# Attention with routed experts: five routing batches, the key weights' fold on ScalarE, evictions ahead of activations, and late gates kept in the rows' place

**Trace summary.** One profiled execution on the slowest core, in us unless ns is written; L12 is line 12 of the kernel. 1 busy time (PEld: TensorE's weight loads), 2 busy tenths in 40 slices (PEclk: granted clock), 3 DMA queues, 4 the chain that ended last, 5 costly groups with the idle time before them and its releaser, 6 DMA issues.

```text
span 972.1 us, 18905 instructions
## 1 busy us (share of the span) xinstructions
PE 923.5 (95%) x7524; PEld 908.4 (93%) x7524; DVE 669.5 (69%) x867; ACT 627.0 (65%) x777; POOL 713.3 (73%) x430
## 2 busy tenths in 40 slices
PE   6898988898999999999999999999999999999977
PEld 5898978787999999999999999999999999999977
DVE  7768845432786767777777767676777776767775
ACT  2664334456567777676777777776767677767654
POOL 2776610062468989889898989898989898989832
PEclk9999989999999999999999999999999999999999
DMA  9876446675011111102010101010101011110101
GB/s 310 276 262 198 147 131 206 184 222 191 6 39 33 34 34 33 60 7 61 12 55 23 50 23 44 23 45 28 39 28 40 28 38 34 33 34 12 38 11 49
DMA packets 53863, 75.94 MB, mean 78 GB/s; under 512 B 6033, under 2 KB 35218, under 8 KB 53394
## 3 DMA queue, kind: packets, MB, share of 16 engines
q1 hardware_dynamic: 41728, 47.72, 16.1%
q0 software_dynamic: 6144, 16.79, 5.5%
q10 hardware_dynamic: 5906, 10.24, 2.8%
HBM read 39.60 MB, written 35.13 MB: 77 GB/s over the span
## 4 chain that ended last, share of the span: by engine, by line
PE 77%; ACT 6%; POOL 5%; issue 4%; DVE 4%; DMA 3%; ACTq 0%; SPq 0%; DVEq 0%
PE ps_s L741 35%; PE ps_o L1097 11%; PE ps_o L1099 11%; PE ps_o L1098 11%; POOL expert_rows_scratch L436 5%; PE ps_y L810 3%; DMA expert_out_scratch<-y_sb 1%; DMA x_all<-in_x 1%; PE ps_t L798 1%; ACT x_all L211 1%; ACT y_sb L855 1%; ACT ring L889 1%; DVE p_lo L1225 1%; ACT p_hi L1169 1%; PE ps_x L202 1%
## 5 line engine op out<-in xcount | busy, mean ns | idle before, releaser
L1284 POOL TENSOR_TENSOR p_lo<-ring,p_hi 128x1024 fp32r<-128x1024 f32 x118 | 283.3, 2401 | 92.2 <-ACT p_hi L1169 92.2
L741 PE MATMUL ps_s<-xq_hi,k_hi 128*128 128x256 f32 x1008 | 285.6, 283 | 1.7 <-issue 1.4
L741 PE MATMUL ps_s<-xq_hi,k_lo 128*128 128x256 f32 x1008 | 284.5, 282 | 0.0
L741 PE MATMUL ps_s<-xq_lo,k_hi 128*128 128x256 f32 x1008 | 284.5, 282 | 0.0
L1097 PE MATMUL ps_o<-vals,p_hi 128*128 128x258 f32 x960 | 273.5, 285 | 5.3 <-DVE p_lo L1225 3.0
L1099 PE MATMUL ps_o<-vals,p_lo 128*128 128x258 f32 x960 | 271.7, 283 | 0.0
L1098 PE MATMUL ps_o<-vals,p_hi 128*128 128x256 f32 x960 | 271.4, 283 | 0.0
L1276 POOL TENSOR_TENSOR ring<-ring,top_z 128x1024 f32<-128x1024 f32 x112 | 270.4, 2414 | 1.2
L769 DVE SCALAR_TENSOR_TENSOR ring<-ps_s,ring 128x1024 f32<-128x1024 f32 x126 | 153.9, 1222 | 116.9 <-ACT ps_s L751 116.9
L747 ACT ACTIVATE ring<-ps_s 128x1024 f32<-128x1024 f32 x126 | 129.5, 1028 | 102.2 <-PE ps_s L741 102.2
L1169 ACT CAST p_hi<-ring 128x1024 fp32r<-128x1024 f32 x128 | 134.3, 1049 | 93.6 <-PE ps_o L1099 90.6
(11 more groups left out here) (220 smaller groups left out, 1189.8 us busy)
## 6 DMA issues: line engine op xcount, KB each, us to landing
xr<-expert_rows_scratch SPq DMA_DIRECT2D x39, 256.0 KB, 3.0
expert_out_scratch<-y_sb ACTq DMA_DIRECT2D x39, 256.0 KB, 3.3
xn_t_scratch<-k_hi SPq DMA_DIRECT2D x16, 256.0 KB, 3.2
xn_t_scratch<-k_lo SPq DMA_DIRECT2D x16, 256.0 KB, 3.7
xq_hi<-xn_t_scratch SPq DMA_DIRECT2D x16, 256.0 KB, 2.7
xq_lo<-xn_t_scratch SPq DMA_DIRECT2D x16, 256.0 KB, 3.0
x_in<-in_x SPq DMA_DIRECT2D x32, 128.0 KB, 2.0
out_y<-x_in SPq DMA_DIRECT2D x32, 128.0 KB, 1.9
```

What stands on the lines that cost most here:

```text
L741: mm = nc.tensor.matmul(chunk_ps(s)[:, kt, :], left, right, start=n == 0, stop=n == 3 * KD - 1)
L1284: nc.gpsimd.tensor_tensor(p_lo[:, e % PBUF], ring[e % RING][:], p_hi[:, e % PBUF].bitcast(F32), ALU.subtract).then_inc(p_lo_done, 1)
```

**Old kernel.**

| | before |
|---|---|
| time, median of 3 (lowest to highest) | 973.32 us (973.26 to 975.97) |
| the profiled execution's own time | 974.05 us |
| its span | 972.1 us |
| TensorE busy | 923.5 us (95%) |
| VectorE busy | 669.5 us (69%) |
| ScalarE busy | 627.0 us (65%) |
| GpSimd busy | 713.3 us (73%) |
| TensorE's share of the chain that ended last | 77% |

**Task.**

```python
xn = layernorm(x)                                   # [1, 4096, 256]
q, k, v = xn @ Wq.T + bq, xn @ Wk.T + bk, xn @ Wv.T + bv
qk = q @ k.T                                        # [4096, 4096]
theta = 0.5 + 0.2 * sigmoid(qk) + 0.15 * tanh(qk) + 0.1 * relu(qk)
s = softmax(theta) @ v @ Wo.T + bo
gates = softmax(xn @ gate_w.T + gate_b)             # 8 experts
top_gates, top_idx = top_k(gates, 2)
sel = (xn @ expert_w[e].T + expert_b[e]) for the two experts of each row
g = silu(sum(sel * top_gates))
out = x + s * g
```

**Change tried.** Five routing batches (2, 2, 3, 4, 5 groups) take the place of four (2, 3, 5, 6), and the gate weights of the first batch are made one step earlier. The subtraction that folds the bias into query and key weights is done by ScalarE at steps 2 and 3, negated, and no longer by GpSimd between two batches of scatters. In the units, ScalarE evicts and stores the unit before ahead of its tangents and exponentials, and four exponentials in place of eight are done there, the other four in the main loop. The filler matmuls ahead of the first unit come after its table and are 12, not 16. For the last two blocks the scaled row and the tangent stay in the gathered row's own buffer, and tangent and gate come one and two steps later; the last block's transposes of the row maxima come one step later.

```diff
--- before.py
+++ after.py
@@ -28,7 +28,7 @@
 
 
 
-BATCHES = (2, 3, 5, 6)
+BATCHES = (2, 2, 3, 4, 5)
 BEND = [sum(BATCHES[:n + 1]) for n in range(len(BATCHES))]
 BT = max(BATCHES) * GT
 UT = 2
@@ -421,11 +421,7 @@
                 layer_norm_terms(pool, nc.gpsimd, Steps(pool, ln_steps[2]), 2)
                 for b, end in enumerate(BEND):
                     if b == 1:
-                        pool.wait_ge(small_in, 16)
-                        pool.wait_ge(qk_in, 32)
-                        less_first(nc.gpsimd, wq_f, wq_sb, 0)
-                        less_first(nc.gpsimd, wk_f, wk_sb, 1).then_inc(qk_folded, 1)
-                        pool.wait_ge(qk_folded, 1)
+                        pool.wait_ge(qk_folded, 2)
                         pool.wait_ge(v_product, 1)
                         pool.wait_ge(v_low, 1)
                         nc.gpsimd.memset(vals[:, :, D:D + 1].bitcast(F32), 1.0)
@@ -488,7 +484,7 @@
                     if f + 2 < NG:
                         xn_transposes(pe, f + 2)
                     if f == A_STEP:
-                        pe.wait_ge(qk_folded, 1)
+                        pe.wait_ge(qk_folded, 2)
                         for h in range(KD):
                             for k in range(KD):
                                 mm = nc.tensor.matmul(ps_a[:, h, :], wk_f[:, k, h * P:(h + 1) * P], wq_f[:, k, :],
@@ -518,6 +514,14 @@
                     act.wait_ge(st_stored[g], 32)
                     nc.scalar.copy(group(k_hi, g), ps_k(g)).then_inc(k_hi_done, 1)
 
+                def first_less(full, raw, col):
+
+                    act.wait_ge(small_in, 16)
+                    act.wait_ge(qk_in, 32)
+                    for k in range(KD):
+                        nc.scalar.activation(full[:, k, 1:], raw[:, k, 1:], ACT.Identity, scale=-1.0, bias=raw[:, k, 0:1])
+                    return nc.scalar.mul(full[:, :, 0:1], small_sb[:, :, E + col:E + col + 1], -1.0)
+
                 def expert_high(n):
                     k, half = EW_PARTS[n]
                     act.wait_ge(ew_diff, n + 1)
@@ -541,8 +545,8 @@
                         xn_high(act, f + 2)
                     if f + 3 < NG:
                         normalise(act, f + 3)
-                    if f == 10:
-                        act.wait_ge(qk_folded, 1)
+                    if f in (2, 3):
+                        first_less(*((wq_f, wq_sb, 0), (wk_f, wk_sb, 1))[f - 2]).then_inc(qk_folded, 1)
                     if f == A_STEP + 1:
                         act.wait_ge(a_product, 1)
                         nc.scalar.copy(a_hi[:], ps_a[:]).then_inc(a_high, 1)
@@ -674,7 +678,9 @@
                     if f == A_STEP + 1:
                         dve.wait_ge(a_high, 1)
                         nc.vector.tensor_tensor(a_lo[:], ps_a[:], a_hi[:].bitcast(F32), ALU.subtract).then_inc(a_low, 1)
-                    if f - 3 in BEND:
+                    if f - 2 in BEND[:1]:
+                        gate_weights(0)
+                    if f - 3 in BEND[1:]:
                         gate_weights(BEND.index(f - 3))
                     if f - NG - 1 in range(len(EW_PARTS)):
                         expert_diff(f - NG - 1)
@@ -718,7 +724,7 @@
             third = ps_y[:].rearrange("p a t d -> p (a t) d")
 
             FOLD_N, ROWS_N, MAX_N, TOP_N, SHIFT_N = 4, 5, 6, 7, 8
-            EXP_N = {12: 0, 14: 1, 15: 2, 16: 3, 17: 4, 19: 5, 20: 6, 21: 7}
+            EXP_N = {12: 0, 15: 1, 18: 2, 21: 3}
             zfold0, top_z0 = zmax[:, 0], zmax[:, 1:2]
             ps_zt, ps_top = ps_s[:, 0, 0], ps_s[:, 0, 2]
             UNITS_FROM = next(s for s in range(EARLY) if UNITS[s])
@@ -833,8 +839,8 @@
                                 mm = nc.tensor.transpose(ps_top[:, q * P:(q + 1) * P], row_max[:, q].broadcast_to([P, P]), ident[:])
                             mm.then_inc(top_ready, 1)
                         if u == 0:
-                            busy(ps_t[:, 0, 0, 0:P], 16)
                             pe.wait_ge(table_ready, 1)
+                            busy(ps_t[:, 0, 0, 0:P], 12)
                             transposes(0)
                             pe.wait_ge(b_done, UNITS_FROM)
                         col = pe.value_load(table[0:1, 1, u:u + 1], min_val=0, max_val=(E - 1) * D)
@@ -874,6 +880,9 @@
                             split(0)
                         if u + 1 < NU:
                             split(u + 1)
+                        if u > 0:
+                            evict(u - 1)
+                            store_unit(u - 1)
                         if n == 0:
                             if s == EARLY - 1:
                                 act.wait_ge(rows_listed, 1)
@@ -887,9 +896,6 @@
                             act.wait_ge(d_done, EXP_N[n] + 1)
                             er = ring[EXP_N[n]]
                             nc.scalar.activation(er[:], er[:], ACT.Exp, scale=0.1).then_inc(exp_done, 1)
-                        if u > 0:
-                            evict(u - 1)
-                            store_unit(u - 1)
                 evict(NU - 1)
                 store_unit(NU - 1)
 
@@ -1042,6 +1048,26 @@
                 def scale_step(j, q):
                     return CPB * j + PV_LAG + 3 + q
 
+
+                def tanh_step(j, q):
+                    return scale_step(j, q) + (1 if scale_step(j, q) + 1 < NS else 2)
+
+                def gate_step(j, q):
+                    return scale_step(j, q) + (1 if scale_step(j, q) + 1 < NS else 3)
+
+                def tiles_at(step, s):
+                    return [(j, q) for j in range(NB) for q in range(GT) if step(j, q) == s]
+
+                def mix_step(j, q):
+                    return scale_step(j, q) + 1
+
+                def late(i):
+                    return tanh_step(i // GT, i % GT) > scale_step(i // GT, i % GT) + 1
+
+
+                def gate_parts(i):
+                    return (yg[:, i % GT, 0], yg[:, i % GT, 0]) if late(i) else (ps_w[:, 0], ps_w[:, 1])
+
                 @block.sync
                 def _(sp):
                     def load_x_rows(i):
@@ -1122,7 +1148,7 @@
                             weigh(w, tiles)
                         if s == NS:
                             maxima(j)
-                        if c == 0 and 1 < j <= NB:
+                        if c == 0 and 1 < j < NB or s == NS + 1:
                             pe.wait_ge(max_done, j)
                             after(pe, top_done, j - 1)
                             for q in range(GT):
@@ -1134,8 +1160,9 @@
                     def weigh_first(j, q):
                         i = GT * j + q
                         act.wait_ge(yg_loaded[q], 32 * (j + 1))
-                        after(act, g_done, i)
-                        nc.scalar.activation(ps_w[:, 0], yg[:, q, 0], ACT.Identity, scale=weight[:, i, 0:1]).then_inc(y1_done, 1)
+                        if not late(i):
+                            after(act, g_done, i)
+                        nc.scalar.activation(gate_parts(i)[0], yg[:, q, 0], ACT.Identity, scale=weight[:, i, 0:1]).then_inc(y1_done, 1)
 
                     def shift_rows(j):
                         act.wait_ge(top_ready, j)
@@ -1144,25 +1171,25 @@
 
                     def gate_tanh(i):
                         act.wait_ge(mix_done, i + 1)
-                        nc.scalar.activation(ps_w[:, 1], yg[:, i % GT, 1], ACT.Tanh).then_inc(tanh_done, 1)
+                        nc.scalar.activation(gate_parts(i)[1], yg[:, i % GT, 1], ACT.Tanh).then_inc(tanh_done, 1)
 
                     for s in range(EARLY, NS + PV_LAG):
                         j, c = s // CPB, s % CPB
                         if s < NS:
                             after(act, p_lo_done, s - RING + 1)
                             tanh_half(act, s)
-                        for q in range(GT):
-                            if (s - scale_step(0, q) - 1) % CPB == 0 and s > scale_step(0, q):
-                                gate_tanh(GT * ((s - scale_step(0, q) - 1) // CPB) + q)
+                        if s < NS:
+                            for j2, q in tiles_at(tanh_step, s):
+                                gate_tanh(GT * j2 + q)
                         for e in casts(s):
                             er = ring[e % RING]
-                            if CPB <= e < LAST:
+                            if len(EXP_N) <= e < LAST:
                                 act.wait_ge(d_done, e + 1)
                             elif e >= LAST:
                                 act.wait_ge(d_last, e - LAST + 1)
-                            if e >= CPB:
+                            if e >= len(EXP_N):
                                 nc.scalar.activation(er[:], er[:], ACT.Exp, scale=0.1).then_inc(exp_done, 1)
-                            if s == NS:
+                            if s == NS + 1:
                                 shift_rows(j)
                             act.wait_ge(exp_done, e + 1)
                             after(act, pv_done, e - PBUF + 1)
@@ -1171,21 +1198,23 @@
```

(26 more changed lines are left out.)

**Predicted.** TensorE fills nearly all of the span, but the change acts where other engines pace it. From 973.3 us, 2 for routing, 3 for units and 6.5 for the tail come off: about 962 us, range 956.5 to 968.

**Outcome.** Faster: a run takes 1.2% less time than it did.

| | before | changed |
|---|---|---|
| time, median (lowest to highest) | 973.29 us (971.76 to 975.97), 4 runs | 959.63 us (957.64 to 964.12), 4 runs |
| profiled execution's own time | 974.05 us | 958.36 us |
| span | 972.1 us | 956.6 us |
| TensorE busy | 923.5 us (95%) | 917.3 us (96%) |
| ratio to before | | 0.9875, 95% interval 0.9845 to 0.9905 |

The forecast was 962 us, with 956.5 to 968. The sum held. Of its three terms the one for the routing was too small by more than the noise; those for the units and the tail came out somewhat smaller than forecast, within the noise.

A forecast was written before the change was run, and what follows sets the result against it.

The forecast's parts named there:

- the routing: Ahead of the expert units: scatters finish up to 5 us earlier, first scores some 5 us later; 2 us gained.
- the units: In the expert units: earlier evictions and four exponentials instead of eight shorten the 2.48 us unit spacing; 3 us gained.
- the tail: Last blocks: no serial VectorE-ScalarE waits before the exponentials, maxima's transposes a step later; 6.5 us gained.
- a slack of 7 us: Ahead of the first unit: first scores may come about 7 us later before delaying it; some 5 us was expected.
- The fold: GpSimd's scatter queue: moving the bias subtraction to ScalarE frees, with a 0.97 us wait, up to 5 us.
- an exponential costs 0.35 us: In the units: each of eight costs 0.35 us; four behind evictions cost little, the four moved find ScalarE idle.
- two round trips: Last blocks: scaled row, mix, tanh, exponential pass serially between VectorE and ScalarE twice, delaying exponentials; part of 6.5 us.
- the low part at 935.53 us: Last blocks: this low part should start at about 931 us, the last one a further 2 to 3 us earlier.
- late gathered rows block ScalarE: Last block: its second tile is scaled before it has to be; part of the slower case, 976 us, chance 0.03.
- the ScalarE fold and the fifth ranking outrun the slack: Ahead of the first unit: 2.6 + 3.6 us delay exceeds about 7 us if weights arrive late; 976 us, slower 0.03.

**Why the total came out and its routing term did not.**

**The measured outcome.** The forecast took 2 us for the routing, 3 for the units and 6.5 for the tail off 973.3 us, which gave 962. The kernel went from 973.29 to 959.63 us (ratio 0.9875, which is 12.2 us). The routing with its filler is the largest part: put alone into the old kernel it took 966.50 us against 971.47, 5.0 us by the medians and 6.3 by the ratio (4.3 to 8.3). The tail is about 5 us: with the tail alone put back the kernel took 964.17 us, 4.5 us more by the medians and 5.2 by the ratios. The order in the units adds 1 to 2 us: alone on the old kernel 1.2 us, undone in the new one 1.4 us by the medians and 2.2 by the ratios, neither told from nothing by its interval. By the ratios the parts add up to 12.4 to 13.7 us.

**Routing, forecast 2 us, measured 4.3 to 6.3: the term was too small by a step that was left out.** The forecast had the rows' scatters up to 5 us earlier, the first scores 5 us later against a slack of 7 us, and 2 us left. Right were the scatters (the last was issued at 120.56 us in place of 126.71), the later scores (first tangent 3.18 us later) and the head start left at the first unit (2.31 us). What was missing is TensorE's clock. Before, TensorE ran out of scores and filler at 128.87 us and waited for the first unit's rows (timeline of TensorE in the kernel before; in brackets the idle before and what ended it):

```profile
125.13 3.74 PE L195 MATMUL ps_t<-ident 128*128 128x128 f32 x32
132.81 1.09 PE L798 MATMUL ps_t<-ident,xr 128*128 128x128 f32 x4 [3.94 <-DMA xr<-expert_rows_scratch]
134.11 1.12 PE L798 MATMUL ps_t<-ident,xr 128*128 128x128 f32 x4 [0.21 <-DMA xr<-expert_rows_scratch]
```

The window 125 to 145 us of the kernel before (length, busy us of TensorE, weight loads, VectorE, ScalarE and GpSimd, then granted clock, DMA share, GB/s):

```profile
125.00:145.00 20.00, 15.29 (x104) 14.01 (x103) 8.85 (x11) 7.34 (x11) 2.06 (x3) 0.83 0.48 134
```

The same window of the changed kernel:

```profile
125.00:145.00 20.00, 18.80 (x154) 17.69 (x153) 13.51 (x18) 11.40 (x17) 0.00 (x0) 1.00 0.57 170
```

After 3.94 us of idle the clock was at the lower of its two levels (1.2 of 2.4 GHz): the first unit's products took 2.92 us, where they take 1.68, and from the first products to the second unit's were 3.78 us (135.38 to 139.16) in place of 2.12 (133.07 to 135.19), 1.7 us more. The later scores, which the forecast counted only against the slack, fill that idle. With 2.31 this makes 4.0 us. The Trainium skill, "TensorE: Matmul & The Clock Gate", section "What's actually happening", says that the gate passes half or all of the clock pulses by how busy the engine has been; the trace agrees, with 0.83 in one window and 1.00 in the other. The old kernel with only the units' order changed kept the idle (4.11 us) and the slow first unit (2.93 us); the old kernel with the new routing had neither, with either filler. The mean granted clock of the single executions goes with it: its median is 0.989 to 0.991 in three sets of the kernel before (22, 12 and 7 executions) and 0.9885 with only the units' order changed (12), but 0.993 and 0.9945 with the new routing alone (11 with the old filler, 6 with the moved one).

How much of the routing's gain is the clock's is not shown. With batches and fold put back into the changed kernel (filler as moved) it took 963.92 us, 4.3 us more by the medians, but its trace has a granted clock of 1.00 behind an idle of 1.78 us and a first unit at full speed. Its scores were late by a low clock early on (0.74 in 20 to 40 us, lower than in any other trace here). Over the 7 executions of that kernel the mean clock has the median 0.989 again; in which stretch they lose it is not known. The moved filler was not run alone on the old kernel, so that it may close part of the idle without the new batches.

**The fold, forecast as most of the head start, is worth nothing that the times show.** Put back on GpSimd it made the scatters 3.55 us later and the first unit 1.0 us, and the kernel took 959.92 us, 0.3 us more than the changed one by the medians and 1.6 by the ratios, within the noise. Behind the new batches the first unit waits for TensorE's own queue, not for the rows. For the same reason 16 filler matmuls in their old place cost 1.8 us by the medians: on that queue they were 0.9 us longer on the chain, and the first unit started 1.06 us later.

**Units, forecast 3 us, measured 1.2 to 2.2: the mechanism is in the traces, the size was likely too large (the interval of the run alone reaches 3.2 us).** The forecast was that earlier evictions and fewer exponentials take the waits out of TensorE's products. TensorE's waits for the evictions fell from 8.8 to 1.7 us. With evictions and exponentials both as before they were 9.3 us and the units' stretch 102.1 us, against 94.8. But the arithmetic (an exponential costs 0.35 us) assumed that the exponentials moved to the main loop find ScalarE idle for nothing: they cost 1.4 us there, 683.3 to 683.4 against 681.9 to 682.0 us from its first tangent to that of the last scores, in every trace with four of them moved against every trace with eight among the units. Nearly all of it arises in the loop's first ten steps, 52.4 against 51.1 us. Eight among the units with the evictions ahead took 957.75 us, no more than the changed kernel. What stays open: the traces' units' stretches are 3 to 9 us shorter with the new order (94.2 to 96.7 against 99.7 to 102.8 us) and the medians give 1 to 2. Single executions of the old kernel spread from 967.9 to 976.7 us, and each stretch comes from one execution. The profiled executions were themselves further apart than the medians: 974.05 us before against 968.61 with the new order alone (5.4 us, medians 1.2), and 963.08 with the order put back against 958.36 (4.7 us, medians 1.4). So the traces overstate the gain, and the medians are the better guide.

**Tail, forecast 6.5 us, measured 4.5 to 5.2 by the times: right in mechanism, somewhat too large.** The forecast was that two round trips between VectorE and ScalarE (scaled row, mix, tangent, exponential) hold up the exponentials, and they did: with the old order put back the second tile's scaling waited 2.42 us for the first tile's gate and the exponential stood behind it. The old tail was read from one trace, with 52.0 us from the last scores' first tangent to the end, against 45.4 us now, which is 6.6 us. But in that trace TensorE fell to the lower clock in the tail, as in the run with the tail put back (52.2 us). The window 935 to 945 us of the kernel before (columns as above):

```profile
935.00:945.00 10.00, 8.19 (x55) 8.19 (x56) 7.27 (x10) 6.10 (x7) 0.00 (x0) 0.83 0.00 0
```

The same place in the kernel before with only the units' order changed:

```profile
931.00:941.00 10.00, 8.10 (x67) 8.11 (x68) 8.71 (x12) 6.72 (x7) 0.96 (x1) 1.00 0.03 12
```

TensorE had idled 2.03 us for a low part just before in both. This trace and the two with only the routing changed have the old tail at the full clock, in 50.5, 50.5 and 50.7 us. So the order is worth 5.1 to 5.3 us, close to what the times show, and the rest of the 6.6 us is the clock of that execution.

The forecast's picture of where the gain lies was off as well: the low part at 935.53 us should have come 4.5 us sooner against the scores, and came 2.1 us sooner (15.45 to 13.32 us after the last scores' first tangent), the last one 6.8 us sooner. What it missed is GpSimd. The exponential ahead of that low part now starts as soon as GpSimd's subtraction for it has ended, at 922.01 us (timelines of GpSimd and ScalarE, changed kernel):

```profile
919.22 2.79 POOL L1307 TENSOR_TENSOR ring<-ring,top_z 128x1024 f32<-128x1024 f32 x1
```

```profile
921.00 0.51 ACT L1165 ACTIVATE yg<-yg,weight 128x256 f32<-128x256 f32 x1 [2.52 <-DMA yg<-expert_out_scratch,y_row]
922.03 1.06 ACT L1191 ACTIVATE ring<-ring 128x1024 f32<-128x1024 f32 x1 [0.53 <-POOL ring L1307]
```

The forecast had warned that late gathered rows block ScalarE in the last block. ScalarE did wait 2.52 us for them, one block earlier, but the wait cost nothing there: when it was over and the row scaled, ScalarE idled another 0.53 us for GpSimd. Whoever takes the wait for a buffer away uncovers the next one, and it is the one that ends last that counts. The later transposes of the maxima were not run apart from the gates; their share of the tail is not known.

**The warning that the ScalarE fold and the fifth ranking outrun the slack** did not come true: the scores came 3.18 us late against a slack of 7 us, and lateness was even of use. But together with the earlier rows it used the slack up: TensorE's own queue now ends last at the first unit, and of the scatters' 6.15 us only 2.31 are left there.

The total gain was forecast as 11.5 us and measured as 13.7 by the medians and 12.2 by the ratio. It held because a term too small by 2.3 to 4.3 us met two that were too large by 1 to 2 us each. That they offset each other is luck, and the forecast was less exact than it looks.

**What to carry to other kernels.**

When a transfer is on the chain and TensorE idles ahead of its data, count two prices: the wait, and, where the trace shows it, the products after it at the lower clock (here 3.94 us and 1.7 us); work that is merely later may fill the gap for nothing. Once the transfer has been made early enough, ask which queue ends last now, since further head start (here the fold) is worth nothing and filler on the new queue costs its length. An instruction moved from a busy stage to an idle-looking one can have a price there: four exponentials cost 1.4 us in the main loop. And look at the granted clock before a wait is priced from one trace: here 1.3 to 1.5 of the tail's 6.6 us were the clock's.

**What the runs showed of the hardware that was not expected.**

Some of VectorE's instructions took longer while GpSimd computed, and in the stretches looked at they were those with both inputs in SBUF. In the main loop the 128x1024 operations with one input in PSUM took 1.22 us beside GpSimd and without it, and the 32 mixes of the old kernel, with one input in PSUM, 0.47 us on average. In the tail of the old kernel the mix took 0.46 us beside GpSimd's last low part, and the low part on VectorE, with both inputs in SBUF, 1.98 us beside GpSimd's subtraction in place of 1.23 (timeline of VectorE, kernel before; 1.95 to 1.97 us in four other traces):

```profile
926.51 0.46 DVE L1183 SCALAR_TENSOR_TENSOR yg<-yg,weight,ps_w 128x256 f32<-128x256 f32 x1
...
929.62 1.98 DVE L1225 TENSOR_TENSOR p_lo<-ring,p_hi 128x1024 fp32r<-128x1024 f32 x1 [2.31 <-ACT p_hi L1169]
```

With the scaled row kept in the rows' place the mix has both inputs in SBUF. The first of them ran beside the GpSimd subtraction shown above, which also grew, from 2.41 to 2.79 us, and took 2.63 us (timeline of VectorE, changed kernel):

```profile
919.66 2.63 DVE L1212 SCALAR_TENSOR_TENSOR yg<-yg,weight 128x256 f32<-128x256 f32 x1
```

The other three took 0.48 us, with GpSimd not computing. Five more traces with this tail show the same, 2.61 to 2.63 us. The Trainium skill, "GPSIMD Engine Reference", section "1. Specifications", says that GpSimd shares its SBUF interfaces with VectorE and names instructions with two SBUF inputs among those that contend; the trace agrees, with 2.63 against 0.48 us. So moving an operand out of PSUM to free a buffer can have this price. Here VectorE's part of it was off the chain, since VectorE idled 1.10 us behind it; GpSimd's 0.4 us was on it, as the exponential waited for that subtraction.
